# Cosine attention: four contexts of 77 tokens laid in three tiles of 128

### What is the reference?

```python
Qn, Kn, Vn = layernorm(Q), layernorm(ctx), layernorm(ctx)    # ctx: 77 tokens of 128 per batch
q, k, v = Qn @ wq, Kn @ wk, Vn @ wv                          # 16 heads of 64: 1024 columns
qn, kn = q / max(|q|, 1e-12), k / max(|k|, 1e-12)            # per head
out = (qn @ kn.T) @ v                                        # = qn @ (kn.T @ v)
x = Q + out @ wo + bo
x = x + gelu(layernorm(x) @ w1 + b1) @ w2 + b2
```

### What was edited?

The four contexts of a group are placed in three tiles of 128 columns. Batch 0 has columns 0 to 76 of tile 0 and batch 2 those of tile 2. Batch 1 has the last 32 columns of tile 0 and columns 0 to 44 of tile 1; batch 3 has the last 32 of tile 2 and columns 64 to 108 of tile 1. The gaps are zero. Keys and values are projected, squared, normalised and copied by tile, with three buffers instead of two (the third key buffer lies in weights of an earlier layer): tile 1 is made during batch 0, tile 2 during batch 1, none during batch 2, and tile 0 of the next group during batch 3. The key-value product of batches 1 and 3 is computed in two pieces in two banks of PSUM; VectorE adds them (`add_pieces`) where ScalarE copied one before. The copy of the transposed contexts into the tiles is three activations instead of one.

```diff
+    TILES, CUT = 3, 32
+    COLUMNS = (0, 2 * P, P)
+    PIECES = (((0, 0, S),), ((0, P - CUT, P), (1, 0, S - CUT)), ((2, 0, S),), ((2, P - CUT, P), (1, P // 2, P // 2 + S - CUT)))
...
-        f.kc, f.vs, f.qn = k.two(n, parts=S), k.two(n, parts=S), k.two(n)
+        f.kc, f.vs, f.qn = k.two(n) + [f.spare[:, 0:n]], [k.cut(n) for _ in range(f.TILES)], k.two(n)
...
+    def made(f, g, b, has_next):
+
+        if b == T - 1:
+            return [(g.next(), 0)] if has_next else []
+        return [(g, b + 1)] if b + 1 < f.TILES else []
...
         def key_value(g, b):
             m = g.n * T + b
-            pe.wait_ge(s["kc"], m + 1)
-            pe.wait_ge(s["vs"], m + 1)
+            needed = g.n * f.TILES + min(b + 1, f.TILES)
+            pe.wait_ge(s["kc"], needed)
+            pe.wait_ge(s["vs"], needed)
             pe.wait_ge(s["qc"], m + 1)
             for i in range(HALF):
-                for rows in range(2):
-                    h = rows * HALF + i
-                    c = slice(h * f.hd, (h + 1) * f.hd)
-                    last = pe.matmul(f.slot(1)[rows * f.hd:(rows + 1) * f.hd, i * f.hd:(i + 1) * f.hd],
-                                     f.vs[b % 2][:, c], f.kc[b % 2][:, c], start=True, stop=True)
+                for piece, (n, r0, r1) in enumerate(f.PIECES[b]):
+                    for rows in range(2):
+                        h = rows * HALF + i
+                        c = slice(h * f.hd, (h + 1) * f.hd)
+                        at = piece * 512 + i * f.hd
+                        last = pe.matmul(f.slot(1)[rows * f.hd:(rows + 1) * f.hd, at:at + f.hd],
+                                         f.vs[n][r0:r1, c], f.kc[n][r0:r1, c], start=True, stop=True)
...
             # TensorE, by batch
-                if more:
-                    project(*ahead, "k")
+                for tile in f.made(g, b, has_next):
+                    project(*tile, "k")
...
-                if more:
-                    project(*ahead, "v")
+                for tile in f.made(g, b, has_next):
+                    project(*tile, "v")
...
             # ScalarE, the context
-            act.activation(f.cnT[g.u], misc[:, 0:T * S], ACT.Identity, bias=f.bias1[:],
+            wide, rest = f.wide_and_rest(f.cnT[g.u])
+            even, odd = (misc[:, 0:T * S].rearrange("p (h t s) -> p h t s", h=2, t=2)[:, :, t, :] for t in range(2))
+            act.activation(wide[:, :, 0:S], even, ACT.Identity, bias=f.bias1[:], scale=f.gain1[:])
+            act.activation(wide[:, :, P - f.CUT:], odd[:, :, 0:f.CUT], ACT.Identity, bias=f.bias1[:], scale=f.gain1[:])
+            act.activation(rest[:, :, 0:S - f.CUT], odd[:, :, f.CUT:], ACT.Identity, bias=f.bias1[:],
                            scale=f.gain1[:]).then_inc(s["cnT"], 1)
...
             # ScalarE, by batch
-                key_value(g, b)
-                if more:
-                    norms(*ahead, "k")
+                    if b % 2 == 1:
+                        norms(*tile, "k")
+                if b % 2 == 0:
+                    key_value(g, b)
+                    for tile in f.made(g, b, has_next):
+                        norms(*tile, "k")
...
+        def add_pieces(g, b):
+
             m = g.n * T + b
+            dve.wait_ge(s["at"], m + 1)
+            wait(dve, s["mm"], m - 1)
+            dve.tensor_reduce(f.atb[b % 2].rearrange("p a b -> p (a b)"), f.slot(1).rearrange("p (i n) -> p n i", i=2), AX,
+                              ALU.add).then_inc(s["atb"], 1)
...
             # VectorE, by batch
-                if more:
-                    inverse_norms(*ahead, "k")
-                    values(*ahead)
+                for tile in f.made(g, b, has_next):
+                    inverse_norms(*tile, "k")
+                if b % 2 == 1:
+                    add_pieces(g, b)
+                for tile in f.made(g, b, has_next):
+                    values(*tile)
```

More of the change, by code:

```diff
@@ L1449, with __init__ @@
     O, MISC = 6, 7
-    def __init__(f, k):
+    TILES, CUT = 3, 32
+    COLUMNS = (0, 2 * P, P)
+    PIECES = (((0, 0, S),), ((0, P - CUT, P), (1, 0, S - CUT)), ((2, 0, S),), ((2, P - CUT, P), (1, P // 2, P // 2 + S - CUT)))
+    def __init__(f, k, spare):
         A = k.A
-        f.k, f.stage = k, "xattn1"
+        f.k, f.stage, f.spare = k, "xattn1", spare
         f.inner = A["x1_wq"].shape[1]
@@ L1476, in buffers @@
         n = f.inner
-        f.cx, f.cn, f.cnT = k.two(T, P, parts=S), k.cut(T, P, parts=S), k.two(T * S)
+        f.cx, f.cn, f.cnT = k.two(T, P, parts=S), k.cut(T, P, parts=S), k.two(f.TILES * P)
         f.cstats, f.cmom, f.cve, f.crstd = (k.two(T, 6, parts=S), k.two(T, 2, parts=S), k.two(T, parts=S), k.two(T, parts=S))
@@ L1483, in buffers @@
         f.w_parts = [k.cut_rounded(3 * n) for _ in range(2)]
-        f.c_parts, f.q_parts = ([[k.cut_rounded(cols) for _ in range(2)] for _ in range(2)] for cols in (T * S, TILE))
+        f.c_parts, f.q_parts = ([[k.cut_rounded(cols) for _ in range(2)] for _ in range(2)] for cols in (f.TILES * P, TILE))
         f.ss, f.norm, f.inv = k.two(HEADS), k.two(HEADS), k.two(HEADS)
-        f.kc, f.vs, f.qn = k.two(n, parts=S), k.two(n, parts=S), k.two(n)
+        f.kc, f.vs, f.qn = k.two(n) + [f.spare[:, 0:n]], [k.cut(n) for _ in range(f.TILES)], k.two(n)
         f.atb, f.ms, f.qts = k.two(HALF, f.hd), k.cut(f.pairs, P), k.cut(f.pairs, P)
@@ L1489, in buffers, with slot, tiles, given_up @@
         f.stats2, f.mom2, f.ve3, f.rstd2 = k.cut(T, 6), k.cut(T, 2), k.cut(T), k.cut(T)
-    def slot(f, i, parts=P):
-        return f.k.psum[0:parts, f.SLOT[i]:f.SLOT[i] + 2, :].rearrange("p b n -> p (b n)")
+    def slot(f, i):
+        return f.k.psum[:, f.SLOT[i]:f.SLOT[i] + 2, :].rearrange("p b n -> p (b n)")
+    def made(f, g, b, has_next):
+        if b == T - 1:
+            return [(g.next(), 0)] if has_next else []
+        return [(g, b + 1)] if b + 1 < f.TILES else []
+    def tiles(f, g, b, has_next):
+        return f.TILES * g.n + (min(b + 2, f.TILES) if b < T - 1 else f.TILES + has_next)
+    def given_up(f, g, i):
+        return g.n * T if i > 0 else (g.n - 1) * T + 2
+    def wide_and_rest(f, v):
+        return (v[:, 0:2 * P].rearrange("p (h c) -> p h c", h=2), v[:, 2 * P:].rearrange("p (h c) -> p h c", h=2))
     def sync(f, sp):
@@ L1529, in project @@
         def project(g, b, what):
-            m = g.n * T + b
+            m, n = g.n * T + b, g.n * f.TILES + b
             if what == "q":
@@ L1538, in project @@
                     pe.wait_ge(s["parts"], 4 * g.n + 3)
-                parts, own = f.c_parts[g.u], slice(b * S, (b + 1) * S)
+                parts, own = f.c_parts[g.u], slice(f.COLUMNS[b], f.COLUMNS[b] + P)
                 if what == "k":
-                    wait(pe, s["kc"], m)
+                    wait(pe, s["kc"], n)
                     wait(pe, s["ms"], m - 1)
-                    w, out, done = 1, f.slot(0, S), s["k"]
+                    w, out, done = 1, f.slot(0), s["k"]
                 else:
-                    wait(pe, s["vs"], m)
+                    wait(pe, s["vs"], n)
                     wait(pe, s["qts"], m - 1)
-                    w, out, done = 2, f.slot(2, S), s["v"]
+                    w, out, done = 2, f.slot(2), s["v"]
             (high, low), (w_high, w_low) = parts, f.w_parts
@@ L1557, in key_value, with through_wo @@
             m = g.n * T + b
-            pe.wait_ge(s["kc"], m + 1)
-            pe.wait_ge(s["vs"], m + 1)
+            needed = g.n * f.TILES + min(b + 1, f.TILES)
+            pe.wait_ge(s["kc"], needed)
+            pe.wait_ge(s["vs"], needed)
             pe.wait_ge(s["qc"], m + 1)
             for i in range(HALF):
-                for rows in range(2):
-                    h = rows * HALF + i
-                    c = slice(h * f.hd, (h + 1) * f.hd)
-                    last = pe.matmul(f.slot(1)[rows * f.hd:(rows + 1) * f.hd, i * f.hd:(i + 1) * f.hd],
-                                     f.vs[b % 2][:, c], f.kc[b % 2][:, c], start=True, stop=True)
+                for piece, (n, r0, r1) in enumerate(f.PIECES[b]):
[5 more added lines that the diff above has]
+                                         f.vs[n][r0:r1, c], f.kc[n][r0:r1, c], start=True, stop=True)
             last.then_inc(s["at"], 1)
-        def through_wo(g, b, more):
+        def through_wo(g, b, has_next):
             m = g.n * T + b
             pe.wait_ge(s["atb"], m + 1)
-            if more:
-                pe.wait_ge(s["kc"], m + 2)
+            pe.wait_ge(s["kc"], f.tiles(g, b, has_next))
             for i in range(HALF):
@@ L1581, in through_wo, with turn_queries @@
             last.then_inc(s["mm"], 1)
-        def turn_queries(g, b, more):
+        def turn_queries(g, b, has_next):
             m = g.n * T + b
-            if more:
-                pe.wait_ge(s["vs"], m + 2)
+            pe.wait_ge(s["vs"], f.tiles(g, b, has_next))
             pe.wait_ge(s["qn"], m + 1)
@@ L1654, in body @@
                     context(g.next())
-                through_wo(g, b, more)
```

(62 more changed lines are left out.)

### Where does the old version spend its time?

One profiled execution on the slowest core, in us unless ns is written; L12 is line 12 of the kernel. 1 busy time (PEld: TensorE's weight loads), 2 busy tenths in 40 slices (PEclk: granted clock), 3 DMA queues, 4 the chain that ended last, 5 costly groups with the idle time before them and its releaser, 6 DMA issues.

```text
span 1989.9 us, 48540 instructions; the slowest of 8 cores (1976.7 to 1989.9 us)
## 1 busy us (share of the span) xinstructions
PE 1861.5 (94%) x19766; PEld 1447.7 (73%) x19766; DVE 1307.6 (66%) x3588; ACT 1110.2 (56%) x1660; POOL 631.0 (32%) x650
## 2 busy tenths in 40 slices
PE   6999999969999999699999999999999697879999
PEld 3666666648888888577777777777777545667798
DVE  3677777655666664576677677777776487856653
ACT  2555555534444443477777777777777483424421
POOL 3222222104454554422333333333332203734300
PEclk9999999979999999899999999999999897989899
DMA  7000000015554443000000000000000000021000
GB/s 209 10 9 12 9 9 9 3 37 119 105 109 89 87 98 74 10 8 5 5 5 5 5 5 5 5 5 5 5 2 1 22 0 26 2 107 63 2 7 6
DMA packets 33028, 64.58 MB, mean 32 GB/s; under 512 B 5465, under 2 KB 10184, under 8 KB 32296
## 3 DMA queue, kind: packets, MB, share of 16 engines
q1 hardware_dynamic: 31712, 61.11, 12.7%
q10 hardware_dynamic: 1096, 0.37, 0.1%
HBM read 60.39 MB, written 1.08 MB: 31 GB/s over the span
## 4 chain that ended last, share of the span: by engine, by line
PE 65%; DVE 6%; issue 3%; ACT 2%; POOL 2%; DMA 1%; DVEq 0%; SPq 0%; POOLq 0%; ACTq 0%
PE psum L1100 7%; PE psum L1599 6%; PE psum L1551 5%; PE psum L1553 4%; PE psum L1552 4%; PE psum L1078 3%; PE psum L1080 3%; PE psum L1565 3%; PE psum L1079 3%; PE psum L1580 3%; PE psum L1625 3%; PE psum L2424 3%; PE psum L1589 3%; PE psum L2178 3%; PE psum L1632 3%
## 5 line engine op out<-in xcount | busy, mean ns | idle before, releaser
L1856 POOL TENSOR_TENSOR sb_arena<-sb_arena 128x1024 f32<-128x1024 f32 x64 | 122.0, 1906 | 440.8 <-DVE sb_arena L1940 440.8
L1183 POOL TENSOR_TENSOR sb_arena<-sb_arena 128x512 f32<-128x512 f32 x128 | 165.2, 1300 | 175.1 <-DVE sb_arena L1297 121.2
L1928 DVE TENSOR_REDUCE sb_arena<-sb_arena 77x16 f32<-77x1024 f32 (+1 forms) x128 | 154.2, 1205 | 70.0 <-ACT sb_arena L1717 49.7
L1297 DVE TENSOR_TENSOR sb_arena<-sb_arena,psum 128x512 f32<-128x512 f32 x144 | 97.5, 685 | 142.4 <-PE psum L1080 91.0
L1551 PE MATMUL psum<-sb_rounded 128*77 128x512 f32 (+1 forms) x384 | 182.3, 475 | 3.9 <-DVE sb_rounded L1921 3.9
L540 ACT ACTIVATE sb_arena<-psum 77x1024 f32<-77x1024 f32 x128 | 131.0, 1024 | 92.4 <-PE psum L427 92.4
L1156 ACT ACTIVATE sb_arena<-psum 128x512 f32<-128x512 f32 x144 | 86.1, 598 | 167.7 <-PE psum L1080 164.5
L1100 PEld LDWEIGHTS psum<-sb_f_down,sb_arena 128*128 128x128 f32 x1152 | 150.0, 192 | 16.9 <-POOL sb_arena L1183 6.2
L1100 PE MATMUL psum<-sb_f_down,sb_arena 128*128 128x128 f32 x1152 | 152.9, 276 | 2.7 <-POOL sb_arena L1183 2.6
L235 POOL TENSOR_TENSOR sb_ln_ve<-sb_ln_mom,sb_eps 128x4 f32<-128x4 f32 x72 | 20.3, 282 | 421.7 <-DVE sb_ln_mom L229 421.6
L1552 PE MATMUL psum<-sb_rounded 128*77 128x512 f32 (+1 forms) x384 | 151.9, 396 | 0.0
(11 more groups left out here) (318 smaller groups left out, 4483.5 us busy)
## 6 DMA issues: line engine op xcount, KB each, us to landing
sb_arena<-f_spread SPq DMA_DIRECT2D x32, 1024.0 KB
sb_arena<-in_ctx_T_dram SPq DMA_DIRECT2D x16, 154.0 KB, 2.2
sb_arena<-in_ctx_tok_dram SPq DMA_DIRECT2D x16, 154.0 KB
sb_x<-in_x_dram SPq DMA_DIRECT2D x2, 1216.0 KB, 18.0
sb_x_wide<-f_spread SPq DMA_DIRECT2D x4, 512.0 KB, 5.8
sb_arena<-f_spread SPq DMA_DIRECT2D x4, 512.0 KB, 7.5
sb_x_wide<-in_f_w_dram SPq DMA_DIRECT2D x1, 2048.0 KB, 12.4
sb_x<-in_f_w_dram SPq DMA_DIRECT2D x4, 512.0 KB, 6.4
```

Of the source, the lines that this page charges most:

```text
L1183: pool.tensor_tensor(f.h[c % f.ring], f.prod[c % 2], f.spread[g.u][:, c, :], ALU.mult).then_inc(s["h"], 1)
L1856: pool.tensor_tensor(q, q, f.inv[1].unsqueeze(2).broadcast_to([P, HEADS, f.hd]), ALU.mult).then_inc(s["qn"], 1)
L1928: dve.tensor_reduce(f.ss[j][0:n], f.sq[j][0:n].rearrange("p (h d) -> p h d", h=HEADS), AX, ALU.add).then_inc(s["ss" + e], 1)
```

### How long did it take before?

| what | value |
|---|---|
| time, median of 3 | 1991.92 us (lowest 1991.71) |
| profiled execution: time, span of slowest core | 1991.69 us, 1989.9 us |
| granted TensorE clock, mean of the core | 0.969 |
| busy share of the span: TensorE, VectorE, ScalarE, GpSimd | 94%, 66%, 56%, 32% |
| 1000 to 1200 us: TensorE, VectorE, ScalarE, GpSimd busy | 199.81, 143.43, 153.64, 67.61 us |
| 1000 to 1200 us: granted clock, share of DMA | 1.00, 0.02 |

### Did it help?

Change in run time: +6.9%.

The changed kernel takes 2129.95 us (median of four), the kernel before 1992.13 us in the same session: a ratio of 1.069 (95% interval 1.067 to 1.071), 138 us slower. The forecast was 2006 us. In some executions of any kernel the four cores of one die have a lower granted clock and a longer time, so the ratios and the times of the experiments leave these executions out, and for runs 2 to 4, in whose session cores 0 to 3 of the kernel before were slightly slow too, spans of cores 4 to 7 are given as well.

The account below looks back on a forecast made before the run. TensorE was taken as the bound in the cosine attention's loop: 1992 us, less 49 for projections, plus 35 for added matmuls and 28 for waits, gave 2006 us, range 1980 to 2026 us.

Parts of the forecast that it names:

- The price of the added matmuls, 1.08 us for sixteen: Key-value product of two batches per group: 32 matmuls instead of 16, 32 batches times 1.08 us, 35 us more.
- Full granted clock: Cosine attention's loop over 16 groups: TensorE is the bound, working almost without a gap at the full granted clock.
- Two projections fewer per group, 49 us: Keys and values of a group: six projections instead of eight, 32 of 192 fall away at 1.54 us each.
- Three new waits of 0.8, 0.4 and 0.6 us per group: TensorE before batch 2's context transposes and transposed queries and batch 3's output projection: 1.8 us a group, 28 us.
- ScalarE and VectorE pay nothing: In the attention loop both engines end with no more work than before and pay nothing beyond the waits.
- The way to a faster kernel that the prediction named: ScalarE and VectorE, freed of a quarter of key work, run ahead, waits vanish: 1978 us; faster by over 2%: 0.02.

Follow-up runs that it names:

- runs 2 to 4: Changed kernel with 128-row pieces: 2021.94 us; changed kernel with 64 rows for 32: 2027.04 us; kernel before, only its product cut (64 and 13 rows): 2175.46 us at best.

### Why was the prediction wrong?

The main cause of the 138 us: in batches 1 and 3 the key-value product changes every two matmuls between a piece of 32 rows and a piece of 45 rows, and each such change costs TensorE about 0.14 us; behind the slowed stretch its clock is at half for a while. With nothing but the order exchanged, so that the pieces follow one another, the kernel took 2020 to 2024 us (1.015 of the kernel before, 1.012 to 1.017), and about 108 of the 138 us were gone.

- **The price of the added matmuls, 1.08 us for sixteen: this is the step that failed.** The price was read from a product in which all matmuls have 77 rows, with the remark that fewer rows should not shorten them; that the two heights take turns was left out. The count was right, the rate was not: the cut product takes 4.17 to 4.29 us instead of 2.16. Per group that is 4.1 us on top of the forecast, 66 us in all. That it is the change of height, not the number of rows, is shown by three kernels: with the pieces in sequence the product takes 2.16 us, with all 128 rows in both pieces (still in turn) 2.02 us, and with 64 and 45 rows in turn 1.10 or 2.02 us. By the median spans of cores 4 to 7 the three kernels took 1.015, 1.014 and 1.013 of the time before. Changing every four matmuls instead of every two gave 3.02 us and 1.036 of the time before.
- **"Full granted clock": taken from the kernel before and left standing.** Behind each of the 12 slow products between 1000 and 1316 us the granted clock fell from 1.00 to 0.50, for about 3.4 us (once 6.8). With the pieces in sequence the clock was 1.00 throughout, and TensorE took 2.02 us for the values' projection and the transposes after it in batch 1 (3.61 us in the changed kernel), and 3.10 us for the values' projection and the output product in batch 3, with a 0.4 us wait (3.99 us in the changed kernel). That is 2.5 us per group, 40 us in all; the wait, which disappears under the slower projection, is already set against it. It is a consequence of the slow product: cutting the product alone into 64 and 13 rows, in the kernel before and with nothing else changed, gave 4.17 us and a clock of 0.53 too, and 2142 us on cores 4 to 7, where the kernel before took 1985. Why the clock falls behind 4.2 us of such work, and behind 3.0 us of it in batch 3 and not in batch 1, is not shown.
- **Two projections fewer per group, 49 us: right in number, too high in price.** 192 became 160. But a projection taken away behind a product of the MLP gives back less than the 1.54 us it was priced at. With the pieces in sequence, the stretch from an MLP product to the attention shrank from 2.36 to 1.24 us, and the stretch from the next MLP product to the context's transposes from 2.37 to 1.95 us, of which 0.82 is the new wait. That is 1.12 and 1.24 us, 2.36 instead of 3.08 per group: 38 us instead of 49. In the records of the kernel before, the MLP's matmuls and the projection behind them overlap (one at 1167.97 us lasts 1.13 us, the projection starts at 1168.53), which fits; no run isolates it.
- **Three new waits of 0.8, 0.4 and 0.6 us per group: right in size, where they could show.** With the pieces in sequence they measured 0.82 us before the context's transposes, 0.48 us more before the transposed queries, and 0.52 us more before the output product in batch 3. The profile names no releaser for the first; ScalarE's copy of the MLP, which the forecast named, ends 0.10 us before the transposes start. In the changed kernel itself the third is gone: VectorE's sum of the pieces waits for TensorE (1.31 us) and then fits under a projection at half clock.
- **ScalarE and VectorE pay nothing: right.** Their busy time went from 1110.2 and 1307.6 us to 1077.8 and 1304.3 us. The way to a faster kernel that the prediction named, that this lets them run ahead until the waits vanish, did not come true.

The sum as it should have been, per group: 2.16 (more matmuls) + 4.14 (changes of height) + 2.48 (clock, less the wait it hides) - 2.36 (projections) + 1.82 (waits) = 8.24 us, where the trace has 8.39. With the pieces in sequence a group takes 48.23 us instead of 46.50, 28 us over the loop. So even with its order mended, the packing into three tiles saved nothing here: it gave back 2.36 us a group and paid 2.16 + 1.82.

### What carries over to other kernels?

Price an added matmul by a row of the same shape and the same neighbours: the same number of instructions cost 2.16 or 4.2 us, depending on their order alone. When pieces of 32 rows or fewer and of more rows are needed, do all of one height before the other. Widening the smaller one, here from 32 to 64 rows, removed the cost too, but the added rows must be zero in one operand for the result to stay: here they held 13 tokens of the neighbouring batch, so that run shows only the time. Look at the start-to-start distance and the granted clock of a new stretch, not at its busy share. And when a matmul is removed behind another one, take its price from the whole stretch, for the one in front may have overlapped with it.

### What did the runs show of the hardware that was not expected?

- A change between matmuls of 32 and of 45 rows costs about 0.14 us, as much as four of the 34 ns instructions. Between 13 and 64 rows the product was as slow (4.17 us for 64 instructions). Between 45 and 64 rows, or between two banks, there is no such cost (2.02 us or less). The Trainium skill, "TensorEngine Tiling (Array Packing)", section "Key Properties", has the rule that a change of mode drains the engine and a change of tile does not; the runs agree with it.
- TensorE shown as busy without a gap, with instructions in constant succession, lost half its clock behind 4.2 us at 65 ns per instruction (granted 1.00 during it, 0.50 behind it). The same instructions at 34 ns left it at 1.00; at 47 ns (a change every four matmuls) it fell in batch 3 and stayed in batch 1.
- 64 instructions of 64 and 45 rows in different halves of the array, two output halves each, took 1.10 us, 17 ns each, against 2.02 us when both pieces lay in the same half. The kernel did not gain by it (2027.04 us): TensorE then waited 23.9 us in all, 31 times, for VectorE's sum of the pieces, where it had been 7.6 us, 18 times, with the pieces in sequence.
